# Moving two loads of x from SyncE's queue to ScalarE's queue in an eight-core graph network kernel

## The chip, the cores and the metric

The program runs on the 8 cores of one Trainium2 chip, each core on its own share of the batch, with no exchange between them. The metric is the device time of one execution in microseconds (us), that of the slowest core.

## What is computed

The input x has 32 batches of 256 nodes with 256 features. It is normalised over the features and clipped at zero, taken through three steps of a gated graph network (the same adjacency matrix for both directions), and added to x. Cut to what matters:

```
h = maximum(layernorm(x), 0)
for _ in range(3):
    a  = einsum('nm,bmd->bnd', adj, h)            # both halves of av are this
    av = concatenate([a, a], axis=-1)
    z  = sigmoid(av @ w3.T + b3 + h @ u3.T + c3)
    r  = sigmoid(av @ w4.T + b4 + h @ u3.T + c3)
    hv = tanh(av @ w5.T + b5 + (r * h) @ u5.T + c5)
    h  = (1 - z) * h + z * hv
return x + h
```

## The kernel before

Each core has four batches, in two groups of two. A group is four tiles of 128 nodes x 256 features (`x_in[q]`, tile index 0 to 3; tiles 0 and 1 are batch 0 of the group, tiles 2 and 3 batch 1). The three steps of the two groups alternate on TensorE, six segments in all, while the other engines work on the other group. Every float32 product is made of three passes over a high and a low part of its operands, so each matrix is rounded by ScalarE into `mat_hi` (`round_matrix`, L576 to L578) and its rest is taken by VectorE into `mat_lo` (`split_matrix`, L786 to L790).

The order of the work on every engine is written out by hand, one block for each engine. What matters here is the start, for group 0:

- **SyncE** (L236 to L250) issues all loads, one behind the other, on its one queue: tile 0 of x, tile 1 of x (a loop, L239 and L240), the adjacency matrix (L241), tiles 2 and 3 of x as one load (L242), the matrix U3 (L243), then W3, W4, W5, the biases, the second group's x, U5 and two bias rows. Each load has a semaphore of its own (`x0_loaded[0]`, `[1]`, `[2]`, `loaded["adj"]`, ...).
- **VectorE** (from L854) waits for tile 0 and takes its statistics, waits for tile 1 and takes its statistics (`statistics`, L726), then mean and variance (L732, L737). GpSimd makes the inverse root (`rstd`, L295). VectorE normalises both tiles (`normalise_first`, L751), takes `mat_lo` of the adjacency matrix (L789) and the low part of the tiles (`split_first`, L757). Then it waits for tiles 2 and 3 and takes their statistics, and after that it makes the low part of the transposed state (`split_turned`, L771), for which TensorE waits.
- **ScalarE** (from L659) waits for a constant of GpSimd, runs a one-element Sigmoid (L660), ahead of which its function table is loaded, then rounds the adjacency matrix when that has landed (L578), rounds tiles 0 and 1 (`round_first`, L583), rounds the transposed state (L603) and rounds U3 (L578).
- **TensorE** runs 13 warm-up products (L506), transposes tiles 0 and 1 (`turn`, L357), then `first_aggregate(0)` (L368) and `first_u3(0)` (L389): three passes of four matmuls, of which the first needs `mat_hi` of U3 and the second the low part from L771. The same follows for batch 1, and from there the products of the first step.

ScalarE's own queue is used by the program for three transfers near its end (L707, L719), and for none at the start.

Of the kernel before, what the change touches and what calls it, by code (L numbers as in the profile page):

```python
# [27 lines left out]
def gnn_kernel(nc, x, adj_t, weights, bias_cols_in, bias_rows_in, out):  # L28
# [8 lines left out]


    _, _, RB, D = x.shape
    NCH = adj_t.shape[1]  # L40
    N = NCH * P
# [8 lines left out]
    with ExitStack() as ctx:  # L50
        def sb(name, shape, dt=F32):
            return ctx.enter_context(nc.sbuf_tensor(name, shape, dt))
# [4 lines left out]
        def sem(name):  # L57
            return ctx.enter_context(nc.semaphore(name))
# [23 lines left out]
        x_in = [sb(f"x_in{q}", [P, RB, D]) for q in range(GROUPS)]  # L82
# [42 lines left out]
        x0_loaded = [sem(f"x0_part{n}_loaded") for n in range(3)]  # L125
# [98 lines left out]
        def move_source(k, w):  # L224

            return bounce[k].rearrange("(q i) w e -> w i q e", i=BK)[w]

        def move_target(q, k, w):
            return moved[q][w * BK:(w + 1) * BK, k].rearrange("i q b f -> i q (b f)")
# [6 lines left out]

        @block.sync
        def _(sp):
            for n in range(NCH):  # L239
                sp.dma_start(x_in[0][:, n], x[0][:, n]).then_inc(x0_loaded[n], 16)  # L240
            sp.dma_start(adj_nat[:], adj_t).then_inc(loaded["adj"], 16)  # L241
            sp.dma_start(x_in[0][:, NCH:RB], x[0][:, NCH:RB]).then_inc(x0_loaded[2], 16)  # L242
            sp.dma_start(u_nat["u3"][:], weights["u3"]).then_inc(loaded["u3"], 16)  # L243
            sp.dma_start(w_sum["w3"][:], weights["w3"][:, 0:KC]).then_inc(loaded["w3"], 16)
            sp.dma_start(w_nat["w4"][:], weights["w4"]).then_inc(loaded["w4"], 16)
            sp.dma_start(w_nat["w5"][:], weights["w5"]).then_inc(loaded["w5"], 16)
            sp.dma_start(bias_cols[:], bias_cols_in).then_inc(loaded["cols"], 16)
            sp.dma_start(x_in[1][:], x[1]).then_inc(x1_loaded, 16)
            sp.dma_start(u_nat["u5"][:], weights["u5"]).then_inc(loaded["u5"], 16)
            sp.dma_start(bias_rows[:], bias_rows_in).then_inc(loaded["rows"], 16)  # L250

            def bounce_out(s, k):
                sp.wait_ge(blocks_ready, KC * s + k + 1)
                sp.dma_start(bounce[k].rearrange("p w e -> p (w e)"),
                             blocks[:, k].rearrange("p w b f -> p (w b f)")).then_inc(bounced[k], 16)

            def move_in(s, k, parts):

                sp.wait_ge(bounced[k], 16 * (s + 1))
                for w in parts:  # L260
                    sp.dma_start(move_target(s % GROUPS, k, w), move_source(k, w)).then_inc(moved_in[k], 16)

            for s in range(LAST):
                bounce_out(s, 0)
                bounce_out(s, 1)
                move_in(s, 0, range(BP))
                move_in(s, 1, range(BP) if s < LAST - 1 else range(BP // 2))


            sp.wait_ge(y0_ready, KC)  # L270
            sp.dma_start(out[0], y_out[0][:]).then_inc(y_stored, 16)
            for i in range(RB - 1):

                sp.wait_ge(y1_ready, i + 1)
                sp.dma_start(out[1][:, i], y_out[1][:, i]).then_inc(y_stored, 16)

            sp.wait_ge(y_stored, 16 * (1 + RB))
# [296 lines left out]
        def _(act):  # L574
# [81 lines left out]
                    nc.scalar.activation(chunk(nat_hi[q], k), moved_chunk(q, k), ACT.Copy).then_inc(nat_hi_ready, 1)  # L656


            act.wait_ge(neg_half_ready, 1)  # L659
            nc.scalar.activation(warm[:], neg_half[:, 0:1], ACT.Sigmoid)  # L660

# [344 lines left out]
```

## Time and profile before

| | us |
|---|---|
| median of 3 runs | 120.75 |
| lowest, highest run | 120.65, 121.02 |
| the profiled execution, its own time | 120.32 |
| its span on the slowest core (core 4) | 118.5 |
| spans of all cores | 117.6 to 118.5 |
| TensorE busy on core 4 | 110.6 (93%) |
| VectorE, ScalarE, GpSimd busy | 81.7, 60.7, 8.7 |

A span is counted on each core from its first to its last instruction; the time has some two us more around it. In the rows below, L12 is line 12 of the kernel. PE is TensorE, PEld its weight load, DVE is VectorE, ACT ScalarE, POOL GpSimd, SP SyncE; a q behind the name is that engine's sequencer, which issues transfers (DMAs). Start times are us from the start of the core's span.

### The profile page before, as it was taken

The numbers are of one execution on the slowest core, as the hardware profiler recorded it, in microseconds if no ns is written. First come the engines' busy times: TensorE is split into PE (matmuls) and PEld (weight loads), VectorE is DVE, ScalarE is ACT, GpSimd is POOL, SyncE is SP. The second block draws the span as 40 slices with busy tenths as digits, with TensorE's granted clock in tenths as the row PEclk, the third lists the DMA queues.
The fourth block names the chain that finished last, engine by engine and source line by source line (L and its number), as shares of the span: only waits on it lengthen the run. The fifth ranks groups of instructions, "written<-read, shape, count | busy, mean of one in ns | idle before, by whom it ended". The sixth has DMA issues, their size and how long they took to land.

```text
span 118.5 us, 1963 instructions; the slowest of 8 cores (117.6 to 118.5 us)
## 1 busy us (share of the span) xinstructions
PE 110.6 (93%) x581; PEld 93.5 (79%) x581; DVE 81.7 (69%) x150; ACT 60.7 (51%) x101; POOL 8.7 (7%) x17
## 2 busy tenths in 40 slices
PE   4948999999999999999999999999999999999960
PEld 3727888879987787987878978879887789888950
DVE  0369999763999929897249788079785097757572
ACT  3152686679926675258272465480753752275040
POOL 4023200600000000000000000000000000000630
PEclk9999999999999999999999999999999999999998
DMA  1798950000003530015300225100245000254404
GB/s 13 212 268 293 241 129 6 0 3 0 0 0 119 153 82 6 19 69 179 87 0 6 91 94 138 34 0 0 89 127 140 7 0 0 91 168 97 181 21 157
DMA packets 9660, 9.83 MB, mean 83 GB/s; under 512 B 1201, under 2 KB 7089, under 8 KB 9650
## 3 DMA queue, kind: packets, MB, share of 16 engines
q1 hardware_dynamic: 9074, 9.19, 25.4%
q0 software_dynamic: 144, 0.26, 1.3%
q10 hardware_dynamic: 432, 0.26, 0.9%
q8 instruction: 5, 0.08, 0.3%
q14 instruction: 5, 0.04, 0.1%
HBM read 6.04 MB, written 3.67 MB: 82 GB/s over the span
## 4 chain that ended last, share of the span: by engine, by line
PE 86%; DVE 4%; DMA 3%; issue 2%; ACT 1%; POOL 1%; DVEq 1%; SPq 0%; ACTq 0%; POOLq 0%
PE ps_r L314 12%; PE ps_r L315 12%; PE ps_r L316 12%; PE ps_h L316 7%; PE ps_h L315 7%; PE ps_h L314 7%; PE ps_r L402 5%; PE ps_h L402 5%; PE ps_a L315 4%; PE ps_a L316 4%; PE ps_a L314 4%; DMA x_in<-dram_x 3%; PE ps_r L389 2%; PE ps_a L368 1%; PE ps_t L357 1%
## 5 line engine op out<-in xcount | busy, mean ns | idle before, releaser
L315 PE MATMUL ps_r<-a_lo,mat_hi 128*128 128x512 f32 x40 | 15.9, 397 | 0.0
L314 PE MATMUL ps_r<-a_hi,mat_hi 128*128 128x512 f32 x40 | 15.9, 397 | 0.0
L316 PE MATMUL ps_r<-a_hi,mat_lo 128*128 128x512 f32 x40 | 15.8, 395 | 0.0
L845 DVE TENSOR_TENSOR nat_lo<-moved,nat_hi 128x512 fp32r<-128x512 f32 x8 | 5.3, 690 | 14.0 <-ACT nat_hi L656 13.9
L614 ACT ACTIVATE a_hi<-ps_a 128x512 fp32r<-128x512 f32 x12 | 7.0, 603 | 14.8 <-PE ps_a L316 14.8
L636 ACT ACTIVATE z<-ps_r,bias_z 128x512 f32<-128x512 f32 x12 | 8.2, 688 | 9.8 <-PE ps_r L316 9.4
L622 ACT ACTIVATE r<-ps_r,bias_r 128x512 f32<-128x512 f32 x12 | 8.1, 687 | 6.9 <-PE ps_r L316 5.5
L314 PE MATMUL ps_a<-mat_hi,nat_hi 128*128 128x256 f32 x40 | 11.3, 283 | 0.0
L316 PE MATMUL ps_a<-mat_hi,nat_lo 128*128 128x256 f32 x40 | 11.3, 282 | 0.0
L315 PE MATMUL ps_a<-mat_lo,nat_hi 128*128 128x256 f32 x40 | 11.3, 281 | 0.0
L801 DVE TENSOR_TENSOR rh<-r,hT 128x512 f32<-128x512 f32 x12 | 8.2, 687 | 3.0 <-ACT r L622 3.0
L794 DVE TENSOR_TENSOR a_lo<-ps_a,a_hi 128x512 fp32r<-128x512 f32 x12 | 8.2, 689 | 2.9 <-ACT a_hi L614 2.7
L307 POOL TENSOR_TENSOR kept<-x_in,zh_less_h 128x256 f32<-128x256 f32 x4 | 2.8, 738 | 86.8 <-DVE zh_less_h L944 86.8
L316 PEld LDWEIGHTS ps_r<-a_hi,mat_lo 128*128 128x128 f32 x40 | 7.5, 188 | 1.9
L314 PEld LDWEIGHTS ps_r<-a_hi,mat_hi 128*128 128x128 f32 x40 | 7.5, 188 | 1.8
L628 ACT ACTIVATE rh_hi<-rh 128x512 fp32r<-128x512 f32 x12 | 7.6, 633 | 2.6 <-DVE rh L801 2.3
L315 PEld LDWEIGHTS ps_r<-a_lo,mat_hi 128*128 128x128 f32 x40 | 7.5, 188 | 1.7
L806 DVE TENSOR_TENSOR rh_lo<-rh,rh_hi 128x512 fp32r<-128x512 f32 x12 | 8.2, 691 | 0.8 <-ACT rh_hi L628 0.2
L314 PE MATMUL ps_r<-hT_hi,mat_hi 128*128 128x512 f32 x20 | 8.0, 399 | 0.0
L315 PE MATMUL ps_r<-hT_lo,mat_hi 128*128 128x512 f32 x20 | 7.9, 397 | 0.0
L316 PE MATMUL ps_r<-hT_hi,mat_lo 128*128 128x512 f32 x20 | 7.9, 395 | 0.0
L314 PEld LDWEIGHTS ps_a<-mat_hi,nat_hi 128*128 128x128 f32 x40 | 7.5, 189 | 0.2
(137 smaller groups left out, 254.0 us busy)
## 6 DMA issues: line engine op xcount, KB each, us to landing
bounce<-blocks SPq DMA_DIRECT2D x10, 256.0 KB, 2.1
moved<-bounce SPq DMA_DIRECT2D x38, 64.0 KB, 2.3
w_nat<-dram_w SPq DMA_DIRECT2D x2, 512.0 KB, 8.9
u_nat<-dram_u SPq DMA_DIRECT2D x2, 256.0 KB, 7.9
x_in<-dram_x SPq DMA_DIRECT2D x1, 512.0 KB, 10.3
dram_out<-y_out SPq DMA_DIRECT2D x1, 512.0 KB, 3.4
dram_out<-y_out SPq DMA_DIRECT2D x3, 128.0 KB, 1.9
x_in<-dram_x SPq DMA_DIRECT2D x2, 128.0 KB, 3.6
```

Source lines behind the costliest of these rows:

```text
L314: pe.matmul(dst, st_hi, mv_hi, start=first, stop=False, skip_group_check=True)
L315: pe.matmul(dst, st_hi, mv_lo, start=False, stop=False, skip_group_check=True)
L316: return pe.matmul(dst, st_lo, mv_hi, start=False, stop=last, skip_group_check=True)
L402: return pe.matmul(dst[:, o, :], st[:, mat, k, o * P:(o + 1) * P], mv[:, k, :], start=start, stop=stop, skip_group_check=True)
L614: nc.scalar.activation(a_hi[:, c, :], ps_a[:, c, :], ACT.Copy).then_inc(a_hi_ready, 1)
L622: nc.scalar.activation(r[:, o, :], ps_r[:, o, :], ACT.Sigmoid, bias=bias_r[:, o:o + 1]).then_inc(r_ready, 1)
L628: nc.scalar.activation(rh_hi[:, c, :], rh[:, c, :], ACT.Copy).then_inc(rh_hi_ready, 1)
L636: nc.scalar.activation(z[:, o, :], ps_r[:, o, :], ACT.Sigmoid, bias=bias_z[:, o:o + 1]).then_inc(z_ready, 1)
L794: nc.vector.tensor_tensor(a_lo[:, c, :], ps_a[:, c, :], bits(a_hi[:, c, :]), ALU.subtract).then_inc(a_split, 1)
L801: nc.vector.tensor_tensor(rh[:, c, :], r[:, c, :], hT[q][:, c, :], ALU.mult).then_inc(rh_ready, 1)
L806: nc.vector.tensor_tensor(rh_lo[:, c, :], rh[:, c, :], bits(rh_hi[:, c, :]), ALU.subtract).then_inc(rh_split, 1)
L845: nc.vector.tensor_tensor(chunk(nat_lo[q], k), moved_chunk(q, k), chunk(bits(nat_hi[q][:]), k), ALU.subtract).then_inc(nat_split, 1)
```

## The change

Two of the three loads of group 0's x leave SyncE's list. ScalarE issues them on its own queue as its first instructions: tile 1, then tiles 2 and 3. SyncE issues tile 0, the adjacency matrix, U3 and the rest, in the order that they had. Nothing else is changed; semaphores and waits are the same.

```diff
         @block.sync
         def _(sp):
-            for n in range(NCH):
-                sp.dma_start(x_in[0][:, n], x[0][:, n]).then_inc(x0_loaded[n], 16)
+            sp.dma_start(x_in[0][:, 0], x[0][:, 0]).then_inc(x0_loaded[0], 16)
             sp.dma_start(adj_nat[:], adj_t).then_inc(loaded["adj"], 16)
-            sp.dma_start(x_in[0][:, NCH:RB], x[0][:, NCH:RB]).then_inc(x0_loaded[2], 16)
             sp.dma_start(u_nat["u3"][:], weights["u3"]).then_inc(loaded["u3"], 16)
...
+            act.dma_start(x_in[0][:, 1], x[0][:, 1]).then_inc(x0_loaded[1], 16)
+            act.dma_start(x_in[0][:, NCH:RB], x[0][:, NCH:RB]).then_inc(x0_loaded[2], 16)
 
             act.wait_ge(neg_half_ready, 1)
             nc.scalar.activation(warm[:], neg_half[:, 0:1], ACT.Sigmoid)
```

SyncE's list at the start, before (`x_in0` is group 0's x, 128x256 one tile of it and 128x512 two):

```order
L240 DMA x_in0<-dram_x 128x256 x2
L241 DMA adj_nat<-dram_adj_t 128x512
L242 DMA x_in0<-dram_x 128x512
L243 DMA u3_nat<-dram_u3 128x512
L244 DMA w3_sum<-dram_w3 128x512
L245 DMA w4_nat<-dram_w4 128x1024
L246 DMA w5_nat<-dram_w5 128x1024
```

And now:

```order
L239 DMA x_in0<-dram_x 128x256
L240 DMA adj_nat<-dram_adj_t 128x512
L241 DMA u3_nat<-dram_u3 128x512
L242 DMA w3_sum<-dram_w3 128x512
L243 DMA w4_nat<-dram_w4 128x1024
L244 DMA w5_nat<-dram_w5 128x1024
```

The adjacency matrix stands one place further ahead in SyncE's list, U3 and all behind it two places.

ScalarE's list at the start, before (with the semaphores that each instruction waits for):

```order
L573 UNCONDITIONAL_BRANCH [waits barrier_Pool_Activation_PE_DVE_SP_release]
L660 ACTIVATE warm<-neg_half 128x1 [waits neg_half_ready]
L578 ACTIVATE mat_hi<-adj_nat 128x512 [waits adj_loaded]
L583 ACTIVATE nat_hi0<-normed0 128x256 [waits normed0_batch0_ready] x2
L603 ACTIVATE hT_hi0<-ps_t 128x2x256 [waits turned]
L578 ACTIVATE mat_hi<-u3_nat 128x512 [waits u3_loaded]
```

And now:

```order
L571 UNCONDITIONAL_BRANCH [waits barrier_Pool_Activation_PE_DVE_SP_release]
L657 DMA x_in0<-dram_x 128x256
L658 DMA x_in0<-dram_x 128x512
L661 ACTIVATE warm<-neg_half 128x1 [waits neg_half_ready]
L576 ACTIVATE mat_hi<-adj_nat 128x512 [waits adj_loaded]
L581 ACTIVATE nat_hi0<-normed0 128x256 [waits normed0_batch0_ready] x2
L601 ACTIVATE hT_hi0<-ps_t 128x2x256 [waits turned]
L576 ACTIVATE mat_hi<-u3_nat 128x512 [waits u3_loaded]
```

Two issues that wait for nothing stand ahead of the one-element Sigmoid and its table load; the rest of the list has kept its order.

## Rows read from the trace of the kernel before

**Rows 1.** Span and granted TensorE clock of each core.

```profile
core 0: 118.3 us, clock 0.998
core 1: 118.0 us, clock 1.000
...
core 4: 118.5 us, clock 0.996
core 5: 117.6 us, clock 0.992
```

**Rows 2.** Chain that ended last, core 4, in time: start us, us, what.

```profile
1.48 3.65 DMA x_in<-dram_x
...
5.22 0.44 DVE stats L726
...
11.31 1.32 PE ps_r L389 x8
```

**Rows 3.** Windows, core 4: window, length, busy of each engine, PE clock, DMA, GB/s.

```profile
11.31:30.00 18.69, 18.59 (x108) 16.06 (x109) 14.45 (x35) 13.68 (x26) 3.06 (x3) 1.00 0.26 67
30.00:110.00 80.00, 80.00 (x407) 67.35 (x406) 57.74 (x88) 41.48 (x65) 0.00 (x0) 1.00 0.22 67
```

**Rows 4.** The same chain on core 0.

```profile
1.97 4.93 DMA adj_nat<-dram_adj_t
...
11.13 1.32 PE ps_r L389 x8
```

**Rows 5.** The same chain on core 5.

```profile
10.38 1.32 PE ps_r L389 x8
```

**Rows 6.** The same chain on core 1.

```profile
2.90 6.32 DMA u_nat<-dram_u
...
10.82 1.32 PE ps_r L389 x8
```

**Rows 7.** Timeline of core 4's start: start us, us, engine, line, op, [idle before <-releaser].

```profile
1.06 0.85 SPq L240 DMA_DIRECT2D x_in<-dram_x  x2
...
1.85 1.28 ACT L660 ACT_TABLE_LOAD   x1 [1.85 <-POOL neg_half L284]
...
1.96 0.42 SPq L241 DMA_DIRECT2D adj_nat<-dram_adj_t  x1
...
2.90 0.43 SPq L243 DMA_DIRECT2D u_nat<-dram_u  x1
3.14 0.20 ACT L660 ACTIVATE warm<-neg_half 128x1 f32<-128x1 f32 x1
...
4.63 0.43 DVE L726 BATCH_NORM_STATS2 stats<-x_in 128x6 f32<-128x256 f32 x1 [4.63 <-DMA x_in<-dram_x]
...
5.22 0.43 DVE L726 BATCH_NORM_STATS2 stats<-x_in 128x6 f32<-128x256 f32 x1 [0.17 <-DMA x_in<-dram_x]
5.38 0.74 SPq L248 DMA_DIRECT2D x_in<-dram_x  x1
...
7.03 0.63 ACT L578 ACTIVATE mat_hi<-adj_nat 128x512 fp32r<-128x512 f32 x1 [3.69 <-DMA adj_nat<-dram_adj_t]
...
13.46 0.68 DVE L777 TENSOR_TENSOR w_sum<-w_nat 128x512 f32<-128x512 f32 x1
```

**Rows 8.** Timeline of core 0: its first statistics.

```profile
3.85 0.75 DVE L726 BATCH_NORM_STATS2 stats<-x_in 128x6 f32<-128x256 f32 x2 [3.85 <-DMA x_in<-dram_x]
```

**Rows 9.** Timeline of core 3: the earliest rounding of the adjacency matrix.

```profile
5.30 0.63 ACT L578 ACTIVATE mat_hi<-adj_nat 128x512 fp32r<-128x512 f32 x1 [1.95 <-DMA adj_nat<-dram_adj_t]
```

**Rows 10.** Windows of core 4, columns as in rows 3; the last is GB/s of all transfers.

```profile
3.75:5.00 1.25, 1.25 (x5) 0.97 (x4) 0.37 (x1) 0.00 (x0) 0.00 (x0) 1.00 0.49 111
5.00:7.00 2.00, 1.36 (x6) 0.77 (x5) 0.90 (x5) 0.00 (x0) 0.57 (x1) 1.00 1.05 334
```

**Rows 11.** DMA issues by kind: operation, count, KB each, median us to landing.

```profile
moved<-bounce SPq DMA_DIRECT2D x38, 64.0 KB, 2.3
...
moved<-bounce ACTq DMA_DIRECT2D x2, 64.0 KB, 2.3
```

## The prediction

> **What bounds the kernel now.** I read the spans of all cores first [rows 1]. They differ by 0.9 us between core 5 and core 4 at nearly the same granted clock, so something early or local sets a core apart. The chain that ended last on core 4 says what: until 11.31 it runs through a load of x, VectorE and GpSimd, and from 11.31 it stays on TensorE [rows 2]. The windows show the same: TensorE is busy for 18.59 of 18.69 us from there to 30, and for 80.00 of 80.00 us to 110 [rows 3]. So whatever delays the start of that pass (L389, the product of the low part of the state with U3) delays the end by as much. The other cores confirm it. Span less that start is 118.5 - 11.31 = 107.2 on core 4, 118.3 - 11.13 = 107.2 on core 0, 117.6 - 10.38 = 107.2 on core 5 and 118.0 - 10.82 = 107.2 on core 1 [rows 1, 2, 4 to 6]. The whole question is how this one start moves on the core where it is last.
>
> What it rests on differs by core. On core 4 it is tile 1 of x, issued at 1.48 and in flight for 3.65 us, whose statistics start at 5.22 [rows 2]. On core 0 it is the adjacency matrix, in flight for 4.93 us [rows 4], and on core 5 too. On core 1 it is U3, in flight for 6.32 us [rows 6]. Of the other four chains, one (core 3) begins with tile 1, one (core 6) with tile 0, and two (cores 2 and 7) with U3. Three kinds of load are nearly level, and a time that is that of the slowest core follows whichever is last.
>
> **What is removed from SyncE.** Two issues of 0.43 us each (0.85 for the two of L240) [rows 7]. The adjacency matrix loses one issue ahead of it: it was issued at 1.96, and now where tile 1 was, at 1.48, so 0.48 earlier [rows 2, 7]. U3 loses two: 2.90 to 1.96, so 0.94 earlier [rows 7]. Everything behind goes 0.94 earlier too, and gives nothing: VectorE comes to W4, for one, at 13.46 without a wait [rows 7], and W5 and the second group's x are wanted later still. SyncE's slowest issue in this stretch took 0.74 [rows 7], and it has nothing else to do there.
>
> **What is added to ScalarE.** Two issues in front of the table load. ScalarE now starts at 1.85, when GpSimd's constant is there; SyncE starts at 1.06 behind the same barrier [rows 7], so I put ScalarE's first issue at 1.06 and its second at 1.48. At 0.43 each, the table load (1.28) and the one-element Sigmoid (0.20) then end at about 3.5 in place of 3.34. At 0.74 each they end at about 4.1. ScalarE's next work waits for the adjacency matrix until 7.03 on core 4, and until 5.30 on the earliest core [rows 7, 9]. This wait hides the two issues wholly; without it they would cost 0.86. The issue time of tile 1 itself has two ends: 1.06, or 1.85 if ScalarE's sequencer is not free before that. The row nearest to it is SyncE's own start, so I take 1.06, a gain of 0.42 on the issue; the other end is a loss of 0.37. Once issued, a transfer on ScalarE's queue lands as soon as on SyncE's: 2.3 us for both in the stage where the program uses both [rows 11].
>
> **What the earlier issues are worth.** On core 4, tile 1 can't gain more than its wait: VectorE is busy with tile 0 from 4.63 for 0.43, to 5.06, and starts tile 1 at 5.22 [rows 7]. So 0.16 goes, and then tile 0 is the limit, whose issue hasn't moved. On a core that rests on the adjacency matrix the gain is 0.43 (one issue, leaving out the gap of 0.05 between two issues). On a core that rests on U3 it is as much or more, until the next load is the limit.
>
> **What the sharing costs.** Tiles 2 and 3 (256 KB) stood behind the adjacency matrix, and now move beside it. At worst all of it goes first: 256 KB at the 334 GB/s that core 4 moved from 5 to 7 us is 0.78 us, less the 0.48 of earlier issue a loss of 0.30. At best it costs nothing: from 3.75 to 5.00 core 4 moved only 111 GB/s [rows 10], and at 334 there was room for 1.25 x 223 = 279 KB, more than the 256. I take the second end, since that lull lies just where the adjacency matrix is in flight, and a second list of transfers has something to move in it.
>
> The Trainium skill, in "DMA: Bandwidth & Descriptors", section "Issuing engines are not separate DMA queues", speaks against this change: transfers from several issuing engines run on the same 16 DMA engines and interleave, and only the sequencer's issue time is saved. By that rule the sum would be the issue time less a share of the traffic, as in the second rival below. Whether two lists of first loads interleave so, no stage of this trace shows.
>
> **The sum.** The profiled execution took 120.32 us with a span of 118.5, 0.43 under the median of 120.75. In it core 4 would go from 118.5 to 118.34 (-0.16) and core 0 from 118.3 to 117.9 (-0.43), so taken alone it gives 120.16. But core 4's tile 0 was late: its statistics start at 4.63, on the other seven cores at 3.85 (core 0) or before [rows 7, 8]. I take it that this is not what limits most executions. Six of the eight cores don't rest on tile 1, five of them on the adjacency matrix or U3, and there one issue is worth 0.43. Forecast: 120.75 - 0.43 = 120.32.
>
> **Rivals.**
> *Tile 0 is the limit.* If the last core usually looks like core 4, only 0.16 is gained: 120.59. For it speaks that core 4 is the last core here; against it the other seven. Chance 0.20.
>
> *The two tiles share and land together.* Before, tile 0 moved alone and tile 1 landed behind it while VectorE worked on tile 0. If the two lists interleave, tile 0 lands only when tile 1 does. VectorE takes them one behind the other at 0.43 each, so on core 4 both would start from 5.22, and the second would end 0.43 later than now. This decides the time once tile 0 lands 0.27 or more later on the last core: 5.66, the end of the second statistics now, less 0.86 is 4.80, against 4.53 (4.63 less some 0.1 of wake-up). The adjacency matrix, 0.30 later at worst, runs beside that, and the two don't add up. Time: 120.75 + 0.43 = 121.18. Against it speaks that tile 0 is 0.78 us or more earlier on the other seven cores [rows 7, 8]. Chance 0.19, of which 0.15 is slower by over 0.3%. The rule named above is the one by which it would go this way.
>
> *ScalarE starts late.* The change then does not do what it says: tile 1 is issued at 1.85, 0.37 later, 121.12. Chance 0.03.
>
> *All three loads come early.* Every core then starts its pass as core 5 does, at 10.38 in place of 11.31 [rows 2, 5]: -0.93, 119.82. For it speaks that U3 gains 0.94 and the lull is filled; against it that tile 0 and the fixed work behind it stay. Chance 0.13.
>
> **How the numbers follow.** A measurement of this kernel can tell 0.3%, or 0.36 us, from no change: faster means under 120.39, slower over 121.11. The forecast has 0.45; it lies close to that bound, so I count 0.33 of it as faster and 0.12 as the same. Faster: 0.33 + 0.13 = 0.46. Same: 0.12 + 0.20 + 0.04 (sharing on a core with time in hand) = 0.36. Slower: 0.15 + 0.03 = 0.18. The range goes from the full gain to the full sharing, 119.8 to 121.2, with the ends of both cases in it and about 0.1 left out on either side.
>
> **What would show it.** In the changed kernel's trace ScalarE's first issue should stand at about 1.06 and its table load should start at about 2; SyncE's issue of the adjacency matrix at 1.48, of U3 at 1.96. ScalarE's rounding of the adjacency matrix should start by some 0.4 earlier on the cores that rest on it, VectorE's two statistics should follow each other without a wait, and the GB/s from 3.75 to 5.00 should rise. TensorE's second pass of L389 should start before 10.9 on the last core, and span less that start should still be 107.2. I am wrong if tile 0's statistics start later than before on most cores, if the adjacency matrix lands no earlier, or if the span less that start grows, which would mean that something behind the start has moved.

## The result, and the profile after

The changed kernel takes 122.56 us in the median of four runs (121.58 to 123.38), the kernel before 120.88 in four runs beside it (120.65 to 121.08): a ratio of 1.0131, 95% interval [1.0084, 1.0178]. It is 1.3% slower, where 120.32 was forecast, and lies outside the range of 119.8 to 121.2.

Its profiled execution took 122.39 us. Spans and granted clocks of its cores, to set beside [rows 1]:

```profile
core 0: 118.7 us, clock 0.993
core 1: 118.0 us, clock 1.000
core 2: 120.5 us, clock 0.981
core 3: 117.5 us, clock 0.995
core 4: 117.6 us, clock 1.000
core 5: 119.1 us, clock 1.000
core 6: 119.3 us, clock 0.997
core 7: 119.8 us, clock 1.000
```

The cores have come apart: 117.5 to 120.5, where all of before lay between 117.6 and 118.5. Two cores gained, and the time is that of the last. Two kinds of core lose, and they have to be kept apart.

The first kind is core 7. Its timeline, with the columns of [rows 7]:

```profile
1.07 0.37 SPq L239 DMA_DIRECT2D x_in<-dram_x  x1
1.07 0.42 ACTq L657 DMA_DIRECT2D x_in<-dram_x  x1
1.49 0.42 SPq L240 DMA_DIRECT2D adj_nat<-dram_adj_t  x1
1.51 0.45 ACTq L658 DMA_DIRECT2D x_in<-dram_x  x1
...
1.96 0.42 SPq L241 DMA_DIRECT2D u_nat<-dram_u  x1
2.06 1.28 ACT L661 ACT_TABLE_LOAD   x1 [2.06 <-POOL neg_half L282]
...
3.98 0.75 DVE L727 BATCH_NORM_STATS2 stats<-x_in 128x6 f32<-128x256 f32 x2 [3.98 <-DMA x_in<-dram_x]
...
8.20 0.63 ACT L576 ACTIVATE mat_hi<-adj_nat 128x512 fp32r<-128x512 f32 x1 [4.65 <-DMA adj_nat<-dram_adj_t]
```

All that was said of the issues came about: both queues start at 1.07, the adjacency matrix is issued at 1.49, U3 at 1.96, the table load follows at 2.06, and the two statistics stand in one row of 0.75 without a wait. But ScalarE begins to round the adjacency matrix only at 8.20. On core 4 before it was 7.03 [rows 7]. The chain that ended last on core 7, beside [rows 4]:

```profile
1.49 6.63 DMA adj_nat<-dram_adj_t
...
8.74 0.71 ACT nat_hi L581 x2
...
11.53 0.70 DVE hT_lo L772
12.36 1.31 PE ps_r L387 x8
```

The matrix was issued 0.48 earlier than on core 0 before and flew 6.63 in place of 4.93. The pass of L387 (L389 before) starts at 12.36, and span less that start is 119.8 - 12.36 = 107.4; on core 0 it is 118.7 - 11.68 = 107.0. On the four cores worked out ahead it was 107.2, so on these two what follows the start is as it was, and the loss lies ahead of it. Cores 1 and 6 have 107.7: there TensorE's last product ends 103.2 us behind that start, as before, but 4.6 and 4.5 us follow it to the end of the span, where before 4.0 to 4.2 did on all cores. What those 0.5 us are stays open. Over all eight cores the matrix lands at 7.15 on average (5.88 to 8.53), before at 6.23 (5.22 to 6.95); each is its issue plus its time in flight.

The GB/s that the cores moved, beside [rows 10]; columns as in [rows 3], core 0 and then core 7:

```profile
3.75:5.00 1.25, 1.25 (x5) 0.96 (x4) 1.03 (x5) 0.00 (x0) 0.00 (x0) 1.00 0.89 116
5.00:7.00 2.00, 2.00 (x7) 1.51 (x6) 0.87 (x3) 0.00 (x0) 0.71 (x1) 1.00 0.76 151
...
3.75:5.00 1.25, 1.25 (x6) 0.97 (x5) 0.91 (x4) 0.00 (x0) 0.00 (x0) 1.00 1.07 118
5.00:7.00 2.00, 1.39 (x7) 0.87 (x6) 0.92 (x5) 0.00 (x0) 0.71 (x1) 1.00 0.56 126
```

The lull is not filled. It stays at 116 and 118 GB/s, and on these cores goes on to 7 us. The DMA share (the mean busy share of the core's 16 DMA engines) is 0.76 to 1.07 in the first three rows and 0.56 in the last: in three of the four stretches the engines are mostly busy with packets and yet move little. The mean over the eight cores from 3.75 to 5.00 is 175 GB/s at a share of 0.65 before and 153 at 0.95 after; from 5 to 7 it is 240 before and 198 after.

The second kind is core 2, which sets the time here. Its chain, beside [rows 2]:

```profile
1.06 5.81 DMA x_in<-dram_x
6.97 0.24 DVE stats L727
...
9.33 0.42 DVE normed L752
9.89 0.95 PE ps_t L355 x4
10.84 2.77 PE ps_a L366 x12
13.62 1.50 PE ps_r L387 x12
```

Here tile 0 itself was in flight for 5.81 us, with the same issue at 1.06 as on every core. TensorE's own rows on core 2, and its window (granted clock third from the end):

```profile
9.89 0.95 PE L355 MATMUL ps_t<-ident,normed 128*128 128x128 f32 x4 [2.57 <-DVE normed L752]
10.72 1.19 PE L366 MATMUL ps_a<-mat_hi,nat_hi 128*128 128x256 f32 x4
11.71 1.05 PE L366 MATMUL ps_a<-mat_lo,nat_hi 128*128 128x256 f32 x4
```

```profile
10.00:14.00 4.00, 4.00 (x20) 3.63 (x20) 3.79 (x12) 1.70 (x4) 1.23 (x2) 0.57 0.90 238
```

TensorE had run out of warm-up products at 7.32 and stood idle for 2.57 us. Behind that its granted clock is 0.57 from 10 to 14 us, so for most of that stretch the lower of its two levels, 1.2 GHz, and twelve adjacency products take 2.77 us.

What the single execution can't tell is how often either happens. For that I use the spans of the single cores in the timed runs: the median core for the ordinary case, and the share of cores of 119.5 us and more for the late ones. Of the kernel before that share was 1 to 5 in 100 on the four chips used. Medians of cores, shares and ratios leave out executions that lie far behind the rest (the slow state), while the profiles of two experiments below (tiles 2 and 3 ahead on one queue, and tile 1 issued later) are of such executions.

### The profile page after: what moved, and what is told of

Same layout as the page of the kernel before. It is cut to its first block, busy times and chain, and to the rows that moved or that the text cites. A ratio compares the mean times of both kernels' runs of the same rounds, so it can differ in the third digit from the quotient of the medians.

```text
span 120.5 us, 1963 instructions; the slowest of 8 cores (117.5 to 120.5 us)
## 1 busy us (share of the span) xinstructions
PE 112.3 (93%) x581; PEld 95.4 (79%) x581; DVE 81.4 (68%) x150; ACT 60.5 (50%) x101; POOL 8.6 (7%) x17
## 4 chain that ended last, share of the span: by engine, by line
PE 80%; DMA 7%; DVE 4%; issue 2%; POOL 1%; ACT 1%; POOLq 1%; DVEq 1%; ACTq 0%
PE ps_r L312 11%; PE ps_r L313 11%; PE ps_r L314 11%; PE ps_h L314 6%; PE ps_h L313 6%; PE ps_h L312 6%; DMA x_in<-dram_x 5%; PE ps_r L400 5%; PE ps_h L400 5%; PE ps_a L314 4%; PE ps_a L313 4%; PE ps_a L312 4%; PE ps_a L366 3%; DMA moved<-bounce 3%; PE ps_r L387 2%
## 5 line engine op out<-in xcount | busy, mean ns | idle before, releaser
L640 ACT ACTIVATE hv<-ps_h,bias_h 128x512 f32<-128x512 f32 x10 | 6.8, 690 | 2.0 <-PE ps_h L314 2.0
```

What stands on the lines that cost most here:

```text
L640: nc.scalar.activation(hv[:, o, :], ps_h[:, o, :], ACT.Tanh, bias=bias_h[:, o:o + 1]).then_inc(hv_ready, 1)
```

## The experiments

Three theories stood at the start. **A**: tiles 2 and 3 ("the pair" from here on), moving beside the adjacency matrix, hold it up. **B**: tiles 0 and 1 share and land together, late. **C**: any second list of first loads lengthens the lull. The runs, each with the mean landing of the matrix and the mean end of the second statistics in its profile, then its timed runs (the median core's span with that of before on the same chip):

| run | matrix lands | 2nd statistics end | median core (before) | cores of 119.5 and more | ratio of the times |
|---|---|---|---|---|---|
| kernel before | 6.23 | 4.74 | | 1 to 5% | |
| the change | 7.15 | 4.98 | 119.15 | 38% | 1.0131 [1.0084, 1.0178] |
| the change again | 6.74 | 4.64 | 118.6 (118.2) | 16% | 1.0088 [1.0050, 1.0126] |
| tile 1 only | 5.67 | 4.61 | 118.2 (118.0) | 10% | 1.0063 [1.0015, 1.0111] |
| tile 1 only, padded | 5.71 | 5.01 | 118.1 (118.4) | 22% | 1.0110 [1.0049, 1.0170] |
| tiles 1 and 2 | 6.76 | 5.16 | 118.55 (118.4) | 25% | 1.0106 [1.0064, 1.0147] |
| tiles 2, 3 only | 7.19 | 5.68 | 119.45 (118.0) | 50% | 1.0116 [1.0076, 1.0157] |
| pair ahead, one queue | 7.90 | 4.78 | 119.0 (118.0) | 18% | 1.0101 [1.0053, 1.0148] |
| pair waits for tile 1 | 5.78 | 4.89 | 123.65 (118.0) | all | 1.0524 |
| before, padded | 6.44 | 4.82 | 118.8 (118.4) | 9% | 1.0024 [1.0003, 1.0045] |
| before, 1 KB touch | 6.80 | 5.28 | 118.6 (118.4) | 8% | 1.0019 [0.9983, 1.0055] |
| tile 1 issued later | 5.91 | 6.83 | 119.5 (118.2) | 58% | 1.0175 [1.0125, 1.0224] |
| matrix second, one queue | 5.31 | 6.18 | 119.65 (118.2) | 63% | 1.0205 [1.0166, 1.0245] |
| before, 6 warm-ups | 6.39 | 4.95 | 118.3 (118.05) | 4% | 1.0047 [1.0010, 1.0083] |

**Tile 1 alone on ScalarE's queue.** Against the change:

```diff
+            sp.dma_start(x_in[0][:, NCH:RB], x[0][:, NCH:RB]).then_inc(x0_loaded[2], 16)
...
-            act.dma_start(x_in[0][:, NCH:RB], x[0][:, NCH:RB]).then_inc(x0_loaded[2], 16)
```

where SyncE's line stands behind the adjacency matrix's.

> Only tile 1 moves to ScalarE's queue; tiles 2 and 3 go back behind the adjacency matrix on SyncE's. Theory A (tiles 2 and 3 moving beside the adjacency matrix hold it up): the adjacency matrix is rounded no later than 7.0 us on all cores, as before, and the time is 120.3 to 120.9. Theory B (two tiles that share and land together): tile 0's statistics start later and the time is about 121.2 or more. Theory C (any second list of first loads lengthens the lull in which hardly a transfer moves): some cores still round the adjacency matrix after 7.4, and the time is 121.5 or more, as with the change.

The matrix lands at 5.67, which is 0.56 earlier than before and 1.48 earlier than in the change: the 0.56 is about the one issue that the prediction counted on, and the 1.48 is what the pair had cost, as A says. Yet the kernel is not faster but 0.6% slower, for two reasons that the expectation didn't have. Half of its ten timed runs lie at 120.2 to 120.8 and half at 121.7 to 122.4, the latter with one or two cores near 120. And all cores lose 0.3 us or more further on: from the start of the second pass to TensorE's last product they take 103.5 us or more, against 103.1 to 103.2 before. ScalarE has a wait there, at a row that had shown none before (core 0):

```profile
24.74 0.63 ACT L594 ACTIVATE nat_hi<-normed 128x512 fp32r<-128x512 f32 x1 [0.40 <-ACT normed L588]
```

ScalarE waits 0.40 us for what it has itself just computed. The two runs below that are called padded are about this row.

**Tiles 2 and 3 alone on ScalarE's queue.** Against the change:

```diff
+            sp.dma_start(x_in[0][:, 1], x[0][:, 1]).then_inc(x0_loaded[1], 16)
...
-            act.dma_start(x_in[0][:, 1], x[0][:, 1]).then_inc(x0_loaded[1], 16)
```

with tile 1 behind tile 0 on SyncE's.

> Only tiles 2 and 3 move to ScalarE's queue, issued at about 1.06; tiles 0 and 1 and the adjacency matrix stand on SyncE's as before. Theory A: the adjacency matrix is rounded at 7.4 or later on several cores and the time is 121.5 to 123, as with the change. Theory B: the time is that of before, 120.9. Theory C: 121.5 or more.

The matrix is at 7.19, and now tile 1, with the pair issued ahead of it, is late as well: its statistics end at 5.68 in place of 4.74. The median core is at 119.45. A holds for the matrix; B doesn't, since tiles 0 and 1 don't share here and the loss is there. For the time, though, this run says less of the matrix: six of its eight chains begin with tile 1. It also has ScalarE's wait of the run before, 0.41 us on all cores.

**The pair issued only when tile 1 has landed.** Against the change:

```diff
-            act.dma_start(x_in[0][:, NCH:RB], x[0][:, NCH:RB]).then_inc(x0_loaded[2], 16)
...
             nc.scalar.activation(warm[:], neg_half[:, 0:1], ACT.Sigmoid)
+            act.wait_ge(x0_loaded[1], 16)
+            act.dma_start(x_in[0][:, NCH:RB], x[0][:, NCH:RB]).then_inc(x0_loaded[2], 16)
```

> As the change, but ScalarE issues tiles 2 and 3 only when tile 1 has landed (about 4 us). Theory A: the adjacency matrix gets most of its time alone and is rounded at 5.0 to 6.5; tiles 2 and 3 land at 7 to 8, in time for their use at about 8.3; the time is 120.2 to 120.8. Theory B: 121.2 or more. Theory C: 121.5 or more.

The matrix lands early (5.78), but A's forecast of the time missed altogether: 126.8 us, not 120.2 to 120.8. The chain of core 0:

```profile
3.92 8.19 DMA x_in<-dram_x
12.21 0.77 DVE stats L728 x2
...
14.36 2.05 PE ps_r L387 x8
```

The pair, 256 KB issued at 3.92, was in flight for 8.19 us. The DMA issues of core 0 (KB each, median us to landing) show with whom it stood:

```profile
w_nat<-dram_w SPq DMA_DIRECT2D x2, 512.0 KB, 7.6
...
x_in<-dram_x ACTq DMA_DIRECT2D x1, 256.0 KB, 8.2
```

W4 and W5, 1 MB, had been issued by SyncE at 2.91 and 3.38. W5 landed at 11.95 and the pair at 12.11, and the pair's first packet began only at 8.14; from there its packets moved among those of W4 and W5. On all eight cores the pair landed 0.05 to 1.1 us behind W5. So the second queue gave it no early start here: it came in just behind W5.

The Trainium skill, in "DMA: Bandwidth & Descriptors", section "Queues, rings and completion order", says that each DMA engine goes round between the queues that it has work for, a packet at a time. From 8.14 us on the trace agrees, as packets of both queues run side by side; what kept the pair's first packet for 4.2 us after its issue, at the engines or ahead of them, this run doesn't show. The rule of the Trainium skill that the prediction cited, from the section "Issuing engines are not separate DMA queues" (the same 16 engines, only issue time saved), agrees with the change: 0.48 us of issue time were saved, and the matrix came 0.5 to 0.9 us later all the same.

**The pair ahead of the matrix, all on SyncE's queue.** Against the kernel before, the one line moved:

```diff
             for n in range(NCH):
                 sp.dma_start(x_in[0][:, n], x[0][:, n]).then_inc(x0_loaded[n], 16)
+            sp.dma_start(x_in[0][:, NCH:RB], x[0][:, NCH:RB]).then_inc(x0_loaded[2], 16)
             sp.dma_start(adj_nat[:], adj_t).then_inc(loaded["adj"], 16)
-            sp.dma_start(x_in[0][:, NCH:RB], x[0][:, NCH:RB]).then_inc(x0_loaded[2], 16)
```

> All on SyncE's one queue, tiles 2 and 3 ahead of the adjacency matrix. If only the bytes ahead of the adjacency matrix count (0.78 us for 256 KB, and its issue 0.47 later), it is rounded some 0.8 us later than before and the time is about 121.5, on all cores alike and with a small spread. Theory C: with one queue the lull stays short (under 1 us), so it costs no more than that, and the spread of the times is that of before; under theory A it is as slow as the change.

The matrix lands at 7.90 (7.49 without one core at 10.76), and the median core is 1.0 above before. Of the 1.26 between 6.23 and 7.49, 0.47 is the later issue; the other 0.79 is the bytes ahead, on one queue alone. So the order of the bytes costs whichever queue they are on, and C is not needed for that part. Whether two queues cost more than these 0.79 the runs don't settle.

**Half of the pair.** Against the change:

```diff
+            sp.dma_start(x_in[0][:, NCH + 1:RB], x[0][:, NCH + 1:RB]).then_inc(x0_loaded[2], 16)
...
-            act.dma_start(x_in[0][:, NCH:RB], x[0][:, NCH:RB]).then_inc(x0_loaded[2], 16)
+            act.dma_start(x_in[0][:, NCH], x[0][:, NCH]).then_inc(x0_loaded[2], 16)
...
-            dve.wait_ge(x0_loaded[2], 16)
+            dve.wait_ge(x0_loaded[2], 32)
```

with SyncE's line behind the matrix.

> The change with half of its disputed part: ScalarE's queue carries tiles 1 and 2, and tile 3 goes on SyncE's queue behind the adjacency matrix (the DVE waits for both). So 128 KB and not 256 KB move beside the matrix. Theory A (it is the bytes beside or ahead of the adjacency matrix that hold it up): the mean landing lies between the 5.67 of no such bytes and the 7.15 of 256 KB, 6.1 to 6.8, and the time between, 121.0 to 122.0. Rival: the delay comes from a second list on the second queue, whatever it carries: 7.0 to 7.3 and 122.4.

The matrix lands at 6.76, between 5.7 with no bytes beside it and 7.15 with 256 KB, as A says, though as late as the change's second profile (6.74). The median core lies near before (118.55 to 118.4), but a quarter of the cores are at 119.5 or more, and the time, 122.21, is above A's band. So the ordinary core and the late ones are two matters, and the run doesn't show that half the bytes cost half.

**ScalarE's program, one instruction longer.** Tile 1 alone with a second warm-up, and the kernel before with a second warm-up; in both:

```diff
             nc.scalar.activation(warm[:], neg_half[:, 0:1], ACT.Sigmoid)
+            nc.scalar.activation(warm_2[:], neg_half[:, 0:1], ACT.Sigmoid)
```

> The run with tile 1 alone on ScalarE's queue, and ScalarE's warm-up activation issued twice, so that its program is longer by two instructions and not by one. Theory P (the 0.40 us that ScalarE waits on its own result at nat_hi near 24.7 us hangs on where its instructions lie, by the program's length): the wait is gone on all cores, the adjacency matrix still lands at 5.7 on average, and the time is about 0.3 below that run, 120.1 to 120.5 where the kernel before has 120.4 to 120.8 beside it. Rival Q (the wait belongs to tile 1's earlier arrival or to a transfer on ScalarE's queue): it stays at 0.40 and the time with it.

> The kernel before with nothing but ScalarE's warm-up activation issued twice: one instruction of 0.20 us more, at 3.3 us, when ScalarE has nothing else to do until the adjacency matrix is there. Theory P: the wait of 0.40 us before nat_hi near 24.7 us appears on all cores, and the time is 0.3 us above the kernel before, 1.002 to 1.004 of it, with loads and landings as before. Rival Q: no such wait, the same time.

On the wait itself P holds on both sides. First tile 1 alone, padded, and then the kernel before, padded, both on core 0:

```profile
24.58 0.63 ACT L595 ACTIVATE nat_hi<-normed 128x512 fp32r<-128x512 f32 x1
```

```profile
25.60 0.63 ACT L596 ACTIVATE nat_hi<-normed 128x512 fp32r<-128x512 f32 x1 [0.40 <-ACT normed L590]
```

In the kernel before nothing else was touched. The other runs fit: with one instruction more for ScalarE the wait is there on all eight cores (tile 1 only, the pair only, before padded), with two more it is on none (the change, its half, tile 1 padded). It costs 1.0024 [1.0003, 1.0045] in the kernel before, whose median core goes from 118.4 to 118.8. The change adds two instructions and is spared it. The time of tile 1 alone, padded, missed: 122.19, not 120.1 to 120.5. Its median core is indeed 0.3 below before, the first to be so. But each of its four timed runs has at least one core at 119.6 or more. The profiled one shows which (core 7's chain):

```profile
1.06 5.66 DMA x_in<-dram_x
7.16 0.42 DVE stats L729
...
9.73 0.98 PE ps_t L357 x4
10.71 2.73 PE ps_a L368 x12
```

It is core 2 of the change over again: tile 0 in flight for 5.66 us, TensorE idle, the slower adjacency products.

**A touch of the adjacency matrix.** Against the kernel before:

```diff
+            act.dma_start(touch[:], adj_t[0:16, 0, 0:16]).then_inc(touched, 16)
             act.wait_ge(neg_half_ready, 1)
             nc.scalar.activation(warm[:], neg_half[:, 0:1], ACT.Sigmoid)
+            act.wait_ge(touched, 16)
```

> The kernel before with a transfer of 1 KB from the adjacency matrix (16 rows of 16 numbers) on ScalarE's queue, issued at 1.06 us, and a wait for it on ScalarE behind its warm-up. Theory T (the stretch near 4 us in which packets take 1 to 2 us is the first touch of the adjacency matrix): it goes or comes earlier, and the matrix lands 0.3 to 1.0 us earlier than 6.2. Theory C (a first transfer on a second queue lengthens that stretch): the matrix lands later than 6.2, by 0.3 or more. Neither: 6.0 to 6.4. The time follows by the same amount, within what one or two more instructions on ScalarE change near 24.7 us.

T falls: the matrix lands at 6.80, later and not earlier. By the letter that is C, by 0.57 against before's profile; against the padded kernel before, on the same chip and at 6.44, it is 0.36. Tile 0 lands at 4.20 on average, against 3.79 there, with 1 KB on a second queue; that is one profile each. The time can't be told from no change.

**Tile 1 issued later.** Against the padded kernel with tile 1 alone:

```diff
+            act.wait_ge(ones_ready, 1)
             act.dma_start(x_in[0][:, 1], x[0][:, 1]).then_inc(x0_loaded[1], 16)
```

> The padded kernel with tile 1 alone on ScalarE's queue, but its transfer waits for GpSimd's first memset, so that it is issued near 1.6 us and not at 1.06, the instant of SyncE's first. What is to be told apart is why one core in eight or so has its first loads 2.5 us late where two queues start together, and then sets the time. Theory S (two first transfers at the same instant): such cores, those above 119.5 us, become as rare as in the kernel before (2 to 5 in 100), tile 1 lands at 4.3 to 5.0, and the time is within 0.3 of the kernel before. Rival Q (any use of a second queue in the first microseconds): 10 to 20 in 100 cores stay above 119.5, and the time is 0.5 to 1.2 above the kernel before.

Both miss. The issue came at 1.67, and with it tile 1 fell behind the adjacency matrix (issued 1.49), so that its statistics end at 6.83 on average, and most cores are late for that reason. That hides what was asked. One core had tile 0 itself late (5.88) though nothing started at the same instant, which speaks against S; one core is no proof.

**The adjacency matrix ahead of tile 1, one queue.** Against the kernel before:

```diff
-            for n in range(NCH):
-                sp.dma_start(x_in[0][:, n], x[0][:, n]).then_inc(x0_loaded[n], 16)
+            sp.dma_start(x_in[0][:, 0], x[0][:, 0]).then_inc(x0_loaded[0], 16)
             sp.dma_start(adj_nat[:], adj_t).then_inc(loaded["adj"], 16)
+            sp.dma_start(x_in[0][:, 1], x[0][:, 1]).then_inc(x0_loaded[1], 16)
```

> The kernel before with the adjacency matrix issued ahead of tile 1 on SyncE's own queue: its issue is as early as in the change (1.5 us), nothing is on a second queue, tiles 2 and 3 stay behind. Theory A (what stands ahead of the matrix or is issued with it sets its landing; issue alone is worth its 0.47): the matrix lands at 5.7, tile 1 at 5.5 to 6.5, so that the second statistics end at 6.3 to 7.3 in place of 4.74, and the time is that of before or up to 0.5 above it, with cores over 119.5 us as rare as before. Rival: the matrix lands no earlier than 6.2, and the time is 0.5 or more above.

The landings are as A forecast or better: the matrix at 5.31, the second statistics ending at 6.18. The price was misjudged: 2.44 us, not up to 0.5, with most cores at 119.5 and more, not as few as before. Core 2's chain:

```profile
1.97 4.76 DMA x_in<-dram_x
6.82 0.44 DVE stats L726
...
9.39 0.73 PE ps_t L357 x4
10.23 2.47 PE ps_a L368 x12
```

The median core loses 1.45, for statistics that end 1.44 later: what is lost on tile 1 is lost whole.

**The change again.** The same kernel.

> The change itself once more, beside the two others on one chip, for more of its cores: by both theories 20 to 40 in 100 of its cores lie above 119.5 us, and its median core, not only its slowest, is 0.7 to 1.2 above that of the kernel before, since the adjacency matrix lands at 6.8 to 7.3 on the ordinary core; the time is 1.2 to 2.0 above the kernel before.

121.6, where before has 120.5; its median core is 0.4 above, and 16% of its cores are at 119.5 or more: all three under what was expected, and the matrix, at 6.74, just under its band. Its profile has no late core and spans of 118.2 to 118.8, and the time there is 120.66. Of the 1.1 us, then, some 0.4 are the ordinary core's, and the rest is that the slowest of eight is drawn from a wider spread.

**Fewer warm-up products.** `WARM_UPS = 13` becomes 6 in the kernel before.

> The kernel before with 6 in place of 13 of the warm-up products with which TensorE fills its time before the first transposes; they are left out, their result is used nowhere. The loads are those of before. So TensorE stands idle some 3 us on every core ahead of its first transposes, as it did for 2.57 us on core 2 of the change, but with nothing late. Theory K (on a late core part of the loss is the clock that TensorE is granted after such an idle stretch, beside the lateness itself): the granted clock of 8 to 14 us falls to about half on all cores, twelve adjacency products take 2.7 us in place of 1.7, the median core rises by 1.0 to 1.8 us and the time lies at 1.2 to 2.0 above the kernel before. Rival R (the late loads alone cost the time, TensorE catches up whatever its clock): the time moves by less than 0.4.

TensorE on core 0 after 2.13 us of idleness:

```profile
6.76 1.09 PE L357 MATMUL ps_t<-ident,normed 128*128 128x128 f32 x4 [2.13 <-DVE normed L751]
7.71 1.19 PE L368 MATMUL ps_a<-mat_hi,nat_hi 128*128 128x256 f32 x4
8.70 1.05 PE L368 MATMUL ps_a<-mat_lo,nat_hi 128*128 128x256 f32 x4
```

The products go at the pace of the change's core 2 (1.19 and 1.05 for four), as K says. The granted clock that K named is on record for this stretch on core 1 alone, 0.51 from 8 to 11 us; on the other cores its records begin only with full clock, at 10.7 us or later. The price is far under K's: the median core rises by 0.25 and the time by 0.47. So on a late core most is the lateness itself. Core 2 of the change agrees: from its first statistics to the second pass it took 7.04 us (6.97 to 14.01), core 4 before 6.68 (4.63 to 11.31), while its first statistics start some 3 us after those of the other cores.

## Why the prediction was wrong, point by point

**What bounds the kernel** held in the main: the end still follows the start of the second pass of L387 by 107.0 to 107.4 us on cores 0 and 7, against 107.2, and by 106.5 to 107.7 on all eight.

**The issues** held to 0.03 us, and ScalarE's two issues were hidden behind its wait for the adjacency matrix, as costed.

**The worth of one earlier issue** for the matrix, 0.43, was sized about right where the pair stays behind it: 0.56 and 0.52 in the two runs with tile 1 alone.

**The step that failed is the one on sharing.** It took "the second end", that 256 KB beside the matrix cost nothing because the lull from 3.75 to 5.00 had room for 279 KB. Two things in it were wrong. The lull is no free capacity: with more transfers waiting, the DMA share in it rose from 0.65 to 0.95, but the cores moved 153 GB/s on average, not more than the 175 of before. And the other end of the bound, 0.78, went by 334 GB/s, which was the highest of the eight cores in the window from 5 to 7; their mean was 240 before and 198 after, at which 256 KB take an estimated 1.1 and 1.3 us. Measured, the pair moves the matrix from 5.7 to 6.74 or 7.15, so it costs 1.0 to 1.5 us, and nothing is left of the 0.48. The runs with the pair left behind the matrix show that it is the pair, and the one with the pair ahead on one queue that 0.79 of it needs no second queue. So the sign that the prediction itself named came: the matrix lands no earlier, but 0.5 to 0.9 later.

**The rival of two tiles landing together** happened on the ordinary core without its price: tiles 0 and 1 landed at 3.6 to 4.2, some 0.2 apart, and both statistics followed from there. On five of the eight cores it is the matrix with which the chain begins. **The rival of all loads coming early** was there on single cores: on cores 3 and 4 of the change the second pass starts at 10.40, and their spans are 117.5 and 117.6.

**What no case had** is the spread. The forecast shifted every core by its own term. But a time that is the slowest of eight cores moves with the share of cores that come late. That share rose from 1 to 5% to 38% and 16% in the change, and to 8, 10, 22 and 25% in the four other kernels with a second queue at the start whose median core stayed within 0.3 us of before. Counted from each kernel's own median core, so that a shift of all cores drops out, cores more than 1.25 us above it are 1 to 2 in 100 in the kernel before, 0 to 3 in its variants padded, with 6 warm-ups and with the pair ahead, and 8 with the matrix second, all on one queue. With tile 1 on ScalarE's queue they are 8 to 22 in 100, but for the run in which the pair waits (1 of 24); with 1 KB there they are 5; with the pair alone there, none of 32. Tile 0 landed after 5.8 us on 5 of the 72 cores in the nine profiles with a second queue, and on none of the 40 in the five with one (latest 4.53); all 5 are in kernels with tile 1 on ScalarE's queue. In these counts late cores go with tile 1 on that queue more than with a second queue as such; why is not shown, nor is the cause of the lull, and the one run made to tell how the late cores come about mixed in another delay. That the late cores alone undo a gain is shown by tile 1 alone, padded: median core 0.3 faster, time 1.1% slower.

## What to carry to other kernels

Before a first load is given to a second queue, ask which bytes it will then move beside or ahead of: loads are to be issued in the order in which they are wanted, over all queues together, and an earlier issue was worth its 0.4 to 0.5 us here only while nothing was moved up beside it. A stretch of low GB/s is not room by itself, not even at a DMA share of 0.5: here more waiting transfers raised the share and not the rate. A rate for a bound is to be taken from all cores, not from the best. Where the time is that of the slowest core, read the spread over all timed runs, and not the profiled one alone.

## What was not expected of the hardware

- In the first microseconds a transfer on ScalarE's queue came in behind SyncE's earlier ones: 256 KB issued at 3.92 us had their first packet at 8.14 and landed at 12.11, W5 issued at 3.38 at 11.95 (core 0 of the run in which the pair waits).
- A stretch of low rate lies near 4 to 6 us in the kernel before and in the change, with a DMA share of 0.89 and 0.76 at 116 and 151 GB/s on core 0 of the change. In the one profile with 1 KB on a second queue tile 0 landed at 4.20, against 3.79 in the kernel before, padded. What causes either stays open.
- One instruction more in ScalarE's program put 0.40 us of waiting ahead of one instruction at 25 us, on all eight cores of three kernels; two more did not. The Trainium skill, in "Runtime: NRT & Kernel Launch", section "Instruction fetch mechanics", says that engines fetch their program in blocks and that crossing from one to the next is mostly hidden. No run here shows whether this wait is such a crossing.
